# Table transpose and scores in DRAM: row-major matrices, or one contiguous block for each piece

**Profile.** The page is one execution under the profiler, slowest core; times in us unless marked ns, Lnnn a source line. Parts: engine busy times, 40 slices in busy tenths (PEclk is TensorE's granted clock), DMA queues, the critical chain, the costliest instruction groups (busy, mean ns, idle before and its releaser), DMA issues.

```text
span 2479.9 us, 48702 instructions
## 1 busy us (share of the span) xinstructions
PE 2271.6 (92%) x18533; PEld 1255.0 (51%) x18533; DVE 1413.5 (57%) x4105; ACT 1184.8 (48%) x2210; POOL 1531.4 (62%) x1609
## 2 busy tenths in 40 slices
PE   3555579999999999999999999999999999999996
PEld 2444455555555555555555555555555554333332
DVE  4676676666667666667666666666666665000000
ACT  1111124444554455555555555555555555666663
POOL 7777777777777777777777777777777740000000
PEclk9677689999999999999999999999999999999999
DMA  5222249999999999999999899988999988999999
GB/s 176 53 54 53 53 149 346 369 374 357 328 319 382 356 328 330 327 362 345 331 330 321 305 327 324 331 304 303 327 329 321 327 319 314 353 347 399 413 417 384
DMA packets 230424, 755.60 MB, mean 305 GB/s; under 512 B 45744, under 2 KB 46000, under 8 KB 230192
## 3 DMA queue, kind: packets, MB, share of 16 engines
q1 hardware_dynamic: 178992, 647.52, 69.8%
q0 software_dynamic: 51200, 104.96, 13.7%
HBM read 342.70 MB, written 409.60 MB: 303 GB/s over the span
## 4 chain that ended last, share of the span: by engine, by line
PE 62%; POOL 25%; issue 8%; DMA 3%; DVE 1%; ACT 0%; SPq 0%; ACTq 0%; DVEq 0%
PE sc_ps L371 44%; POOL emb L356 25%; PE l_ps L413 4%; PE a_ps L397 4%; PE et_ps L387 4%; DMA scores<-stage 2%; PE a_ps L455 1%; PE a_ps L467 1%; PE b_ps L471 1%; PE a_ps L401 1%; PE b_ps L461 1%; PE a_ps L452 1%; DMA emb<-table,idx 0%; ACT stage L505 0%; PE l_ps L426 0%
## 5 line engine op out<-in xcount | busy, mean ns | idle before, releaser
L356 POOL DMA_INDIRECT emb<-table,idx x1600 | 1530.5, 957 | 488.6 <-issue 487.0
L371 PE MATMUL sc_ps<-tab,final_t 128*128 128x512 f32 x3136 | 1513.4, 606 | 14.0 <-ACT stage L505 13.9
L505 ACT ACTIVATE stage<-sc_ps 128x512 f32<-128x512 f32 x1568 | 930.6, 595 | 747.8 <-PE sc_ps L371 716.4
L371 PEld LDWEIGHTS sc_ps<-tab,final_t 128*128 128x128 f32 x3136 | 517.9, 189 | 626.6 <-ACT stage L505 350.4
L521 ACT ACTIVATE emb_t<-et_ps 128x512 f32<-128x512 f32 (+1 forms) x448 | 243.0, 548 | 404.1 <-PE et_ps L387 403.7
L387 PE MATMUL et_ps<-const,emb 128*128 128x128 f32 x1600 | 256.7, 281 | 84.1 <-DMA emb<-table,idx 75.5
L387 PEld LDWEIGHTS et_ps<-const,emb 128*128 128x128 f32 x1600 | 192.9, 143 | 254.8 <-issue 165.1
L610 DVE TENSOR_REDUCE plain<-emb_t 128x16 f32<-128x512 f32 x384 | 263.4, 686 | 57.5 <-ACT emb_t L521 44.1
L397 PE MATMUL a_ps<-emb,cpad 128*32 128x129 f32 x6144 | 212.4, 291 | 3.4 <-DVE cpad L570 3.4
L413 PE MATMUL l_ps<-emb_t,q_pads 128*8 128x192 f32 x4096 | 195.2, 347 | 0.0
L397 PEld LDWEIGHTS a_ps<-emb,cpad 128*32 128x32 f32 x6144 | 182.2, 117 | 17.8 <-issue 10.2
(11 more groups left out here) (78 smaller groups left out, 1403.3 us busy)
## 6 DMA issues: line engine op xcount, KB each, us to landing
scores<-stage SPq DMA_DIRECT2D x776, 512.0 KB
tab<-table_t SPq DMA_DIRECT2D x448, 512.0 KB
emb<-table,idx POOLq DMA_INDIRECT x1600, 4.3
scores<-stage SPq DMA_DIRECT2D x8, 336.0 KB
tab<-table_t SPq DMA_DIRECT2D x4, 336.0 KB
idx<-index SPq DMA_DIRECT2D x1, 787.5 KB, 4.3
w_sb<-w SPq DMA_DIRECT2D x1, 256.0 KB, 4.8
wt_sb<-w_t SPq DMA_DIRECT2D x1, 256.0 KB, 5.0
```

What stands on the lines that cost most here:

```text
L356: pool.indirect_dma_start(emb[b][:, t, 0:HID], None, table, bass.IndirectOffsetOnAxis(ap=idx[:, f, t:t + 1], axis=0),).then_inc(gathered[b ...
L371: nc.tensor.matmul(sc_ps[n % 2][:, 0:cols(q, c)], final_t[:, m * P:(m + 1) * P], tab[u % RING][:, c * COLS:c * COLS + cols(q, c)], start=T ...
L505: nc.scalar.activation(stage[store % STAGES][:, c * COLS:c * COLS + cols(q, c)], sc_ps[n % 2][:, 0:cols(q, c)], ACT.Copy).then_inc(copied, 1)
```

**Old kernel.**

| what | before |
|---|---|
| median of three runs | 2481.62 us (2480.34 to 2483.47) |
| the profiled execution, its time and span | 2481.66 us, 2479.9 us |
| busy: TensorE, GpSimd, VectorE, ScalarE | 2271.6, 1531.4, 1413.5, 1184.8 us |
| the chain that ended last, largest shares | TensorE score products 44%, GpSimd gathers 25%, stores 2% |
| packets of the hardware queue (loads, stores) | 178992, 647.52 MB, 69.8% of 16 engines' span |
| HBM read, written | 342.70 MB, 409.60 MB |

**Task.**

```python
mask = (seq != 0)
item_emb = emb_table[seq]                                   # 1024 x 200 x 128
u = (item_emb @ s_w + s_b).reshape(b, s, K, 128).transpose(0, 2, 1, 3)   # K = 4
capsule_b = zeros(b, K, s)
for _ in range(3):
    capsule_b = where(mask == 0, -10000.0, capsule_b)
    c = softmax(capsule_b, axis=1)
    v = squash(einsum('bks,bksd->bkd', c, u))               # n2/(1+n2) * s/(n+1e-12)
    capsule_b = capsule_b + einsum('bksd,bkd->bks', u, v)
att = einsum('bd,bkd->bk', emb_table[seq[:, -1]], v)
final = einsum('bk,bkd->bd', softmax(att, axis=-1), v)
score = final @ emb_table.T                                 # 1024 x 100000
```

**Change tried.** Each load and store still moves 128 rows of up to 1024 floats (4 KB) between SBUF partitions and DRAM. In DRAM these rows were 100,000 floats apart, slices of a row-major matrix of 100,000 columns; now they follow each other without a gap, and a piece is one block of 512 KB (336 KB for the last). The host cuts the transposed table into such blocks before the launch and puts the result's blocks side by side after it. The gathers read the untransposed table, which stays as it was, and so do all orders, waits and buffers.

```diff
+def block_of(flat, m, q):
+
+    first = P * (m * ITEMS + q * PIECE)
+    return flat[first:first + P * items(q)].rearrange("(p n) -> p n", p=P)
...
-                sp.dma_start(tab[u % RING][:, 0:items(q)], table_t[:, q * PIECE:q * PIECE + items(q)]).then_inc(tab_in[u % RING], 16)
+                sp.dma_start(tab[u % RING][:, 0:items(q)], block_of(table_t, 0, q)).then_inc(tab_in[u % RING], 16)
...
-                sp.dma_start(out[m * P:(m + 1) * P, q * PIECE:q * PIECE + items(q)], stage[store % STAGES][:, 0:items(q)])\
+                sp.dma_start(block_of(out, m, q), stage[store % STAGES][:, 0:items(q)])\
                     .then_inc(stored[store % STAGES], 16)
...
-        "table_t": np.ascontiguousarray(table.T),
+        "table_t": np.concatenate([table[q * PIECE:(q + 1) * PIECE].T.reshape(-1) for q in range(NPIECE)]),
...
-    out = nc.dram_tensor("scores", (BATCH, ITEMS), F32, kind="ExternalOutput").ap()
+    out = nc.dram_tensor("scores", (BATCH * ITEMS,), F32, kind="ExternalOutput").ap()
     build(nc, *args, out)
     r = run_bass_kernel_spmd(nc, [arrays], core_ids=[0])
-    return r.results[0]["scores"]
+    tiles = r.results[0]["scores"].reshape(BATCH // P, P * ITEMS)
+    return np.concatenate([tiles[:, P * PIECE * q:P * (PIECE * q + items(q))].reshape(BATCH, items(q))
+                           for q in range(NPIECE)], axis=1)
```

**Predicted.** GpSimd was taken to set the pace during the gathers, with nothing gained there, and nearly full DMA engines to limit the tail; 2 per cent more rate at about 2 us each saves 4 us, for 2477 us, range 2466 to 2484.

**Outcome.** The edit hardly moved the run time (-0.15%).

With the blocks the kernel takes 2478.43 us (median of 22 runs, 2477.33 to 2480.9) against 2482.42 us (22 runs, 2480.1 to 2484.34): a ratio of 0.9985, 95% interval 0.9979 to 0.9991, 4.0 us faster. The profiled execution took 2477.43 us, with a span of 2475.6 us (2481.66 and 2479.9 before). All runs of this document are in the fast state, and a ratio is computed from all runs of both kernels, so it can differ a little from the quotient of the two medians.

The account below looks back on a forecast made before the run.

Parts of the forecast that it names:

- only the tail can move: While gathers run, GpSimd sets the pace and nothing is counted; only the later stretch of score products alone can gain.
- The bound: After 2310 us: 312 matmuls need 146 us at full rate against about 162, so at most some 16 us lost.
- The size: Full stretch, 2260 to 2466 us: 1 to 4 per cent more rate saves 2 to 8 us, likeliest 4 us.
- The side: Loads and stores alike: rows 4 KB apart and aligned instead of 400,000 bytes apart; no separate size for either.
- The rival: Full stretch: neighbouring rows hit the same part of DRAM, losing 3 per cent, 6 us, for 2488 us; slower given 0.08.

**Why the prediction was right.**

**Main cause.** The change made the kernel 4.0 us faster (2482.42 to 2478.43 us, ratio 0.9985, interval 0.9979 to 0.9991) because the rows of the stores now start on a 256-byte boundary, where every second row was 128 bytes off it (the last piece's still are, 8 of 784 stores). Row-major rows padded by 128 bytes, so that they start on such boundaries and stay 400,128 bytes apart, gave the same 0.9985. Blocks whose rows start 128 bytes off it took 1.0017, and with the stores alone so shifted 1.0018; with the loads alone shifted 0.9988. That the rows lie side by side bought nothing that was measured.

**That only the tail can move**, where TensorE runs score products alone, was right as far as the profiles place the gain. While GpSimd gathers, its pace is its own (957 ns and 956 ns a gather, 487 us of issue in both). From the start of the last run of products to the end the time fell from 377.1 to 374.1 us. Of these 3.0 us, 2.5 are TensorE's idle time for ScalarE (12.3 to 9.8 us), the rest is the drain behind the last copy. The last microsecond of the 4.0 is not placed: the two profiles differ by 1.3 us before the tail, but over the eight layouts that were profiled the start of that run scatters by 2.1 us without order.

**The bound**, that at most some 16 us after 2310 us were lost to transfers, held: TensorE idled 12.3 us there before, and 2.5 us of that were recovered.

**The size** came out, but the term that it rested on did not. The forecast called 1 to 4% more DMA rate a guess, with 2% as likeliest, and let each per cent save 2 us of the full stretch from 2260 to 2466 us, for 4 us and 2477 us. The engines moved 415 GB/s from 2260 to 2400 us before and after, so counting the rate as the forecast did gives no gain there at all. Before, the last of a store's sixteen shares (one for each increment of its semaphore) came about 1.5 us behind the other fifteen and fell further back from store to store (steps of 2.54 us against 2.50 us for the eighth); after, it no longer did. A stage is free, and the kernel done, when the last share has landed: in the last store it came 4.23 us behind the eighth before and 1.61 us after, and that is 2.6 of the 3.0 us, while the eighth itself landed 372.3 and 372.0 us after the start of the last run of products. The time from store to store that ScalarE saw at the end fell by 2.2%, from 2.545 to 2.489 us, but ScalarE waited in this way for some 50 us before and 40 us after, not for 206; that the 4.0 us measured are the 4 us forecast is in part luck.

**The side** was left open by the forecast, which treated loads and stores alike. Only the stores count: loads alone in blocks gave 1.0 (0.9991 to 1.0009).

**The rival** of neighbouring rows crowding the same part of DRAM, for 2488 us, did not show: rows 4 KB apart with their starts on the boundary and rows 400,128 bytes apart with theirs took the same time from the start of the last run of products to the end, 374.1 and 374.0 us.

**The boundary.** A shift of the stores by 128 bytes lengthened the time from the start of the last run of products to the end by 7 us (374.1 to 381.2 us), so multiples of 128 bytes are not enough; rows at an odd multiple of 256 bytes gave the full gain, so 512 are not needed. The Trainium skill, "DMA: Bandwidth & Descriptors", section "How a descriptor splits into AXI transactions", says that a descriptor is cut into pieces that start at 256-byte boundaries, and that the first piece of one which starts between them also fetches the unused bytes below its start, at a cost. The runs agree on the boundary. The Trainium skill tells it of bytes that are read; here reads off the boundary cost nothing that was measured (0.9988 with all loads shifted, 0.9985 with none), and writes did. Why writes pay, and why a single share does when half the rows are off, stays open.

**What to carry to other kernels.**

Where stores of 4 KB rows saturate the DMA engines, look first at where rows start in DRAM, before contiguity: here 128 bytes of padding to a row gave all that the blocks gave, with a smaller edit. In a saturated stretch read the step between the landings that free a buffer, not GB/s; a transfer split over sixteen shares is done with the slowest. And weigh it by the stretch in which something waits for the stores: here that was only the last 65 us (82 us with all rows off), so even all rows off the boundary cost 0.3% against all on it (1.0018 and 0.9985).

**What the runs showed that was not expected.**

- Half of the store rows off the boundary left the mean rate alone (415 GB/s) and slowed the last share of sixteen; all of them off it slowed the eighth share too (409 GB/s, 46% of packets over 162 ns against 1.9%). The time from the start of the last run of products to the end grew by 3.0 us for the first half of the rows and by 4 to 5 us more for the second, by one profile of each kernel.
- One share comes last by a little even with the stores on the boundary: by 0.2 to 0.4 us behind the fifteenth (medians from 2418 to 2462 us in the four kernels with such stores), though no gathers run there. Which engine it is stays open; the trace does not name engines and no run tried it.
- Loads with all rows 128 bytes off a boundary showed no cost from the start of the last run of products to the end (374.0 us against 374.1) while the engines were saturated.
